# The first residual moved from TensorE and ScalarE to VectorE, with the kernel's calls in a new order

### What does this kernel compute?

```python
def attention(h):                              # h = layernorm(x)
    q, k, v = h @ Wq.T, h @ Wk.T, h @ Wv.T
    q, k = rope(q), rope(k)                    # then split into 16 heads
    k_feat, q_feat = elu(k) + 1, elu(q) + 1
    mem_out = q_feat @ (k_feat.T @ v) / (q_feat @ k_feat.sum(rows))
    attn = softmax(q @ k.T / 4) @ v
    g = sigmoid(gate)
    return (g * mem_out + (1 - g) * attn) @ Wo.T
def ffn(h):                                    # W1, W3: 1024 x 256, W2: 256 x 1024
    return fwht(silu(h @ W1.T) * (h @ W3.T)) @ W2.T
x = x + attention(layernorm(x))                # the first residual
x = x + ffn(layernorm(x))                      # the second residual
```

### Which lines change?

`residual_in` and `evac_x2` are gone. The output projection starts its bank itself, and a new VectorE call, `first_residual`, adds that bank to `xs` in place; the second layer norm's statistics then read `xs` instead of PSUM. The q and k products (`project_qk`) issue the four matmuls with the high part of the activations first and wait for the low part only ahead of the last two. The lists of calls of all engines are in a new order, of which a part is shown; the output of batch 0 is stored ahead of the seventh load of maxima.

```diff
@@ SyncE
-            for k in range(5, 7):
-                load_max(k)
+            load_max(5)
+            store(0)
+            load_max(6)
...
@@ ScalarE
-            def evac_x2(b):
-                act.wait_ge(ln_stats, TT * (LN[(2, b)] + 1))
-                act.activation(xs[:, b], pv_bank[:], ACT.Copy).then_inc(x2_s, 1)
...
@@ VectorE
                 else:
-                    dve.wait_ge(wo_ps, b + 1)
-                src = xs[:, b] if which == 1 else pv_bank
+                    dve.wait_ge(x2_s, b + 1)
...
-                    dve.bn_stats(stats[:, tt, :], src[:, tt, :]).then_inc(ln_stats, 1)
+                    dve.bn_stats(stats[:, tt, :], xs[:, b, tt, :]).then_inc(ln_stats, 1)
...
+            def first_residual(b):
+                dve.wait_ge(wo_ps, b + 1)
+                dve.tensor_tensor(xs[:, b], xs[:, b], pv_bank[:], ALU.add).then_inc(x2_s, 1)
...
@@ VectorE's list from batch 0's combination on (cut)
             combine(0, 1)
             features(2)
             row_maximum(24)
+            first_residual(0)
+            row_maximum(25)
             ln_statistics(3)
-            for k in range(25, 27):
+            memory_strips(2)
+            row_maximum(26)
+            ln_normalise(3)
+            row_maximum(27)
+            ln_statistics(4)
+            low_h2T(0)
+            for k in range(28, 30):
                 row_maximum(k)
-            ln_normalise(3)
-            for k in range(27, 30):
+            ln_normalise(4)
+            weights(1, 0)
+            ffn_gate(0)
+            for k in range(30, 32):
                 row_maximum(k)
-            low_h2T(0)
-            ln_statistics(4)
-            memory_strips(2)
-            row_maximum(30)
-            weights(1, 0)
-            row_maximum(31)
-            ln_normalise(4)
-            ffn_gate(0)
...
@@ TensorE
             def project_qk(b, part):
                 pe.wait_ge(hT_hi_s, b + 1)
-                pe.wait_ge(hT_lo_s, b + 1)
...
                 for k in range(DC):
-                    mm = three(bank[:, m, :], (wqkv_hi[:, m, k, cols], wqkv_lo[:, m, k, cols]),
-                               (hT_hi[:, k, :], hT_lo[:, k, :]), k == 0, k == DC - 1)
+                    for w in (wqkv_hi, wqkv_lo):
+                        pe.matmul(bank[:, m, :], w[:, m, k, cols], hT_hi[:, k, :], start=(k == 0 and w is wqkv_hi), stop=False)
+                pe.wait_ge(hT_lo_s, b + 1)
+                for k in range(DC):
+                    mm = pe.matmul(bank[:, m, :], wqkv_hi[:, m, k, cols], hT_lo[:, k, :], start=False, stop=(k == DC - 1))
...
-            def residual_in(b):
-
-                bank = claim(pv_bank)
-                for tt in range(TT):
-
-                    pe.matmul(bank[:, tt, :], ident, xs[:, b, tt, :], start=(tt == 0), stop=False, skip_group_check=True)
-
             def project_out(b, pair):
...
-                bank = pv_bank
+                bank = claim(pv_bank) if pair == 0 else pv_bank
                 for tt in range(TT):
                     mm = pe.matmul(bank[:, tt, :], att[:, 2 * pair, tt * P:tt * P + P], wo[:, pair, :],
-                                   start=False, stop=(pair == 1), skip_group_check=True)
+                                   start=(pair == 0 and tt == 0), stop=(pair == 1), skip_group_check=True)
...
@@ TensorE's list around the first output projection (cut)
             for k in range(0, 2):
                 read_memory(1, k)
-            residual_in(0)
-            project_v(2, 0)
             project_out(0, 0)
-            project_v(2, 1)
-            shifted(16)
+            for k in range(0, 2):
+                project_v(2, k)
             score(24)
-            shifted(17)
+            for k in range(16, 18):
+                shifted(k)
             project_out(0, 1)
-            shifted(18)
-            score(25)
-            shifted(19)
             transpose_features(2)
...
```

More of the change, by code:

```diff
@@ L475, in load_first_k @@
                                   src[:, 0, 1, :].bitcast(F32)).then_inc(stack_in[0], 16)
-            for k in range(0, 2):
[L478 to L483, removed]
+            split_wqkv(0)
+            evac_hT(0)
+            for k in range(1, 3):
+                split_wqkv(k)
+            split_signs()
+            for k in range(0, 2):
+                split_w2_raw(k)
             split_parts(0, 0)
@@ L536, in _ @@
             ffn_tanh(0)
-            evac_att(1, 0)
-            split_parts(2, 1)
+            split_w2()
             for k in range(0, 2):
                 evac_lin(2, k)
+            ffn_tanh(1)
             split_hid(0)
+            evac_att(1, 0)
             evac_hT(3)
             split_max(3)
-            for k in range(1, 3):
-                ffn_tanh(k)
+            split_parts(2, 1)
+            ffn_tanh(2)
             split_hid(1)
-            for k in range(24, 27):
+            for k in range(24, 28):
@@ L561, in _ @@
             evac_att(1, 1)
             ffn_tanh(5)
+            split_hid(4)
             for k in range(32, 34):
                 exp_head(k)
-            exp_elu(3)
[L566 to L576, removed]
+            split_parts(3, 0)
@@ L577, in _ @@
+            ffn_tanh(6)
+            exp_head(34)
+            ffn_tanh(7)
+            exp_head(35)
+            split_hid(5)
+            for k in range(36, 39):
+                exp_head(k)
+            split_hid(6)
+            evac_h2T(1)
+            exp_head(39)
+            ffn_tanh(8)
+            exp_elu(3)
+            evac_att(2, 0)
+            split_max(5)
+            ffn_tanh(9)
             split_hid(7)
+            evac_v(3)
+            ffn_tanh(10)
+            split_hid(8)
@@ L578, in _ @@
             split_parts(3, 1)
[L579 to L584, removed]
+            split_hid(9)
             evac_kfT(3)
-            ffn_tanh(10)
-            for k in range(40, 43):
+            for k in range(40, 45):
                 exp_head(k)
[L589 to L592, removed]
+            split_max(6)
@@ L593, in _ @@
             split_hid(10)
-            exp_head(45)
-            split_max(6)
-            exp_head(46)
             ffn_tanh(11)
+            for k in range(45, 47):
+                exp_head(k)
+            split_hid(11)
             exp_head(47)
+            evac_att(2, 1)
+            exp_head(48)
             for k in range(12, 14):
                 ffn_tanh(k)
[L601 to L604, removed]
+            exp_head(49)
@@ L605, in _ @@
+            for k in range(12, 14):
+                split_hid(k)
+            exp_head(50)
             ffn_tanh(14)
-            exp_head(49)
+            exp_head(51)
             ffn_tanh(15)
[L608 to L611, removed]
             for k in range(52, 54):
                 exp_head(k)
-            evac_x2(2)
-            split_hid(15)
+            evac_h2T(2)
             exp_head(54)
-            evac_h2T(2)
@@ L618, in _ @@
-            evac_lin(3, 0)
+            for k in range(14, 16):
+                split_hid(k)
             exp_head(55)
             evac_att(3, 0)
-            ffn_tanh(16)
+            for k in range(16, 18):
+                ffn_tanh(k)
             split_max(7)
-            evac_lin(3, 1)
-            ffn_tanh(17)
-            split_hid(16)
+            evac_lin(3, 0)
             ffn_tanh(18)
-            split_hid(17)
+            for k in range(16, 18):
+                split_hid(k)
             for k in range(56, 58):
@@ L629, in _ @@
                 exp_head(k)
+            evac_lin(3, 1)
+            exp_head(58)
+            ffn_tanh(19)
+            for k in range(59, 61):
+                exp_head(k)
             split_hid(18)
-            ffn_tanh(19)
-            for k in range(58, 61):
+            exp_head(61)
+            ffn_tanh(20)
+            for k in range(62, 64):
                 exp_head(k)
-            ffn_tanh(20)
+            evac_att(3, 1)
             split_hid(19)
-            for k in range(61, 64):
-                exp_head(k)
@@ L638, in _ @@
[L638 to L642, removed]
             for k in range(21, 23):
+                ffn_tanh(k)
+            for k in range(20, 23):
                 split_hid(k)
@@ L735, in _ @@
                 w2_raw_low(k)
-            for k in range(0, 4):
+            for k in range(0, 2):
                 wide_low(0, k)
[L738 to L741, removed]
+            wide_low(1, 0)
+            for k in range(2, 4):
+                wide_low(0, k)
+            wide_low(1, 1)
+            rope_sums(1, 0)
+            wide_low(1, 2)
+            rope_sums(1, 1)
             low_part(1, 0)
             ln_power(2)
[L744 to L747, removed]
+            wide_low(1, 3)
+            butterfly(pool, 0)
+            norm_linear(0)
             low_part(1, 1)
-            norm_linear(0)
+            butterfly(pool, 1)
             for k in range(0, 2):
@@ L752, in _ @@
             negative_part(2)
+            low_part(2, 0)
+            for k in range(3, 5):
```

(295 more changed lines are left out.)

264 lines of the change are left out of this document (100 added, 164 removed).

### What did one profiled run look like?

The page is one execution under the profiler, slowest core; times in us unless marked ns, Lnnn a source line. Parts: engine busy times, 40 slices in busy tenths (PEclk is TensorE's granted clock), DMA queues, the critical chain, the costliest instruction groups (busy, mean ns, idle before and its releaser), DMA issues.

```text
span 197.8 us, 4093 instructions
## 1 busy us (share of the span) xinstructions
PE 182.5 (92%) x1480; PEld 161.7 (82%) x1480; DVE 156.5 (79%) x315; ACT 99.2 (50%) x199; POOL 89.7 (45%) x83
## 2 busy tenths in 40 slices
PE   7896999979997699999996999999999999989993
PEld 3494799947866597999786989979987997979993
DVE  7499988999999989879788899877596594761661
ACT  3441872953687180627764633745464476133340
POOL 7848094999489033141577420342050143043342
PEclk9999799999999799999999999999999999999999
DMA  5995431341032006000330140014000210000101
GB/s 174 344 410 173 112 103 49 118 134 34 0 88 81 0 3 163 0 10 1 82 86 0 51 116 3 0 36 133 2 3 0 70 43 2 0 3 0 55 3 53
DMA packets 12768, 13.54 MB, mean 68 GB/s; under 512 B 1516, under 2 KB 11980, under 8 KB 12748
## 3 DMA queue, kind: packets, MB, share of 16 engines
q1 hardware_dynamic: 11356, 12.10, 20.0%
q10 hardware_dynamic: 1392, 1.19, 2.1%
HBM read 5.71 MB, written 1.05 MB: 34 GB/s over the span
## 4 chain that ended last, share of the span: by engine, by line
PE 65%; DVE 18%; issue 11%; POOL 3%; ACT 1%; DVEq 0%; POOLq 0%; ACTq 0%
PE score_bank L1300 7%; PE score_bank L1193 7%; PE down_bank L1322 6%; PE exp_bank L1300 6%; PE score_bank L1353 5%; PE exp_bank L1212 5%; DVE xn L830 4%; DVE rowmax_pad L846 4%; PE pv_bank L1227 4%; PE score_bank L1304 3%; PE down_bank L1326 3%; PE exp_bank L1304 3%; DVE ginv L921 2%; DVE prod L857 2%; PE pv_bank L1278 2%
## 5 line engine op out<-in xcount | busy, mean ns | idle before, releaser
L703 POOL TENSOR_TENSOR hid_lo<-wide_raw,hid_hi 128x256 fp32r<-128x256 f32 x32 | 24.1, 760 | 58.0 <-ACT hid_hi L438 57.9
L846 DVE TENSOR_REDUCE rowmax_pad<-score_bank 128x2 f32<-128x512 f32 x64 | 42.1, 684 | 6.5 <-PE score_bank L1193 6.2
L404 ACT ACTIVATE prob<-exp_bank 128x512 f32<-128x512 f32 x48 | 27.6, 599 | 15.7 <-PE exp_bank L1212 15.5
L1193 PE MATMUL score_bank<-k_stack,q_stack 128*128 128x256 f32 x128 | 26.1, 300 | 0.2
L1212 PE MATMUL exp_bank<-q_stack,k_stack 128*128 128x256 f32 x128 | 25.9, 300 | 0.2 <-ACT prob L404 0.2
L1193 PEld LDWEIGHTS score_bank<-k_stack,q_stack 128*128 128x128 f32 x128 | 19.4, 193 | 2.4 <-DVE rowmax_pad L846 1.2
L1300 PE MATMUL score_bank<-h2T_hi,w_hi 128*128 128x256 f32 x80 | 21.4, 291 | 0.0
L1212 PEld LDWEIGHTS exp_bank<-q_stack,k_stack 128*128 128x128 f32 x128 | 19.7, 194 | 1.0 <-ACT prob L404 0.6
L1300 PE MATMUL score_bank<-h2T_hi,w_lo 128*128 128x256 f32 x80 | 20.5, 280 | 0.0
L438 ACT ACTIVATE hid_hi<-wide_raw 128x256 fp32r<-128x256 f32 x32 | 13.2, 416 | 12.4 <-DVE wide_raw L956 9.0
L1322 PE MATMUL down_bank<-w_hi,hid_hi 128*128 128x256 f32 x64 | 16.9, 287 | 0.0
(11 more groups left out here) (150 smaller groups left out, 493.0 us busy)
## 6 DMA issues: line engine op xcount, KB each, us to landing
q_stack<-part_hi SPq DMA_DIRECT2D x16, 128.0 KB
k_stack<-part_hi SPq DMA_DIRECT2D x14, 128.0 KB
xs<-in_x SPq DMA_DIRECT2D x4, 256.0 KB, 3.1
prob<-in_w2T SPq DMA_DIRECT2D x1, 1024.0 KB, 9.6
wide_raw<-in_w1T SPq DMA_DIRECT2D x1, 1024.0 KB, 11.7
wide_raw<-in_w3T SPq DMA_DIRECT2D x1, 1024.0 KB, 12.7
q_stack<-part_lo SPq DMA_DIRECT2D x8, 128.0 KB
out_y<-xs SPq DMA_DIRECT2D x8, 128.0 KB, 1.8
```

The lines of the kernel that those rows point to most:

```text
L404: act.activation(prob_of(n), exp_bank[n % 2][:], ACT.Exp, scale=SCALE).then_inc(prob_s, 1)
L703: pool.tensor_tensor(hid_lo[:, n % 3, :], ffn_work[n % 3], hid_hi[:, n % 3, :].bitcast(F32), ALU.subtract).then_inc(hid_lo_s, 1)
L846: dve.tensor_reduce(rowmax[g % 2][:, h, :], score_bank[n % 2][:], AX.X, ALU.max).then_inc(rowmax_s, 1)
L1193: mm = pe.matmul(bank[:, tt, :], q_stack[:, h, tt * P:tt * P + P], k_stack[:, h, :], start=True, stop=True)
```

### How long did it take before?

| | |
|---|---|
| median of 3 executions | 198.59 us (198.5 to 199.67) |
| the profiled execution: its own time, its span | 199.61 us, 197.8 us |
| TensorE matmuls, busy | 182.5 us (92%), 1480 instructions |
| VectorE, busy | 156.5 us (79%), 315 |
| ScalarE, busy | 99.2 us (50%), 199 |
| GpSimd, busy | 89.7 us (45%), 83 |
| chain that ended last | PE 65%, DVE 18%, issue 11%, POOL 3%, ACT 1% |

### Faster or slower?

The edit saved 5.8% of the run time.

The kernel after took 187.52 us (186.57 to 187.9), the kernel before beside it 198.6 us: a ratio of 0.9423, 95% interval 0.9375 to 0.9472, or 11.1 us less. The predicted range began at 193.0 us.

The account below looks back on a forecast made before the run. VectorE was taken as the fuller engine up to about 70 us, TensorE as the bound later. The terms -2.6 + 1.1 - 0.5 - 0.3 = -2.3 us gave 196.3 us, range 193.0 to 199.5.

Parts of the forecast that it names:

- the new order was put at minus 0.3 us: Calls of all engines: their new order, held impossible to cost call by call, was to save 0.3 us.
- TensorE's 3.2 us wait for VectorE's transpose: Ahead of an output projection in the first part, where VectorE was read as the fuller engine: 3.2 us.
- The identity products at minus 2.6 us: TensorE: 16 identity matmuls worth 3.4 us go; three batches counted, the first waits for VectorE anyhow: minus 2.6 us.
- plus 1.1 us for the addition: VectorE's addition ahead of second layer norm statistics: 0.7 us near 65 us, 0.4 us at the last norm.
- The late wait for the low rows at minus 0.5 us: q and k products begin up to 0.69 us sooner per batch: minus 0.5 us in all.
- The way to the other side: VectorE near full to 70 us; moved calls and longer norm open two more TensorE waits: 201 us; slower by over 1% 0.17.

### Why was the prediction wrong?

**Main cause.** The new order of calls made most of the gain, not the arithmetic moved between engines. With the new order alone the kernel took 190.46 us against 199.2 us before, 8.7 of the 11.1 us. The largest single piece found in it is the place of one GpSimd call, the 4.56 us subtraction for the low part of W2. With that call and the ScalarE copy ahead of it put back into the kernel after, the time rose from 187.5 to 193.0 us; with that call alone moved in the kernel before, it fell from 199.2 to 196.6 us. In its old place the call holds up a VectorE product of two SBUF operands until the call ends (3.77 us in the kernel before and 3.79 us with the call put back, 0.17 us without it). TensorE stands still behind that product and then runs for some microseconds at a granted clock of 0.50.

**The step that failed: the new order was put at minus 0.3 us.** The prediction said that the order can't be costed call by call, and gave it a token. It had named TensorE's 3.2 us wait for VectorE's transpose and read it as VectorE being full, so as a state that stays. The chain of the kernel before had the answer in one piece (start us, us, what):

```profile
61.02 3.79 DVE ginv L921
```

That is a 128x16 product; the seven others of its kind averaged 0.3 us ((5.9 - 3.77)/7 from its group's row). A full engine runs many calls; here one call lasted. In the kernel after VectorE is fuller still from 60 to 70 us, 9.89 us of ten, and TensorE doesn't wait for it there. The diff moved the GpSimd call that ends with the long product. Moving that call alone in the kernel before gave 196.6 us, 2.6 us less, already many times the 0.3 us.

**The identity products at minus 2.6 us, with plus 1.1 us for the addition: near only in the new order.** The prediction took the products off TensorE's time and held that in the later batches, but for the last norm, TensorE has work ready while VectorE adds. In the old order it hadn't enough. There this exchange alone, of identity products and copy for VectorE's addition, made the kernel slower, 201.5 against 199.7 us before beside it. The 0.69 us addition lengthened TensorE's waits at the second norms of batches 1 and 3 by about 0.7 us each, and new waits of 1.0 and 0.2 us came up ahead of two projections, where the identity products had stood. In the new order TensorE has work ready at three of the four second norms (at the last one it waits 0.46 us with the identity products still there, 0.13 us after), and there the two smaller parts together give 2.4 to 2.9 us, where the prediction had 2.0 us. The addition's own duration, 0.69 us, was right.

**The late wait for the low rows at minus 0.5 us: not seen.** The q and k products were to begin on the high rows while VectorE still makes the low ones. With this and without it the residual change in the old order took 201.52 us. The first batch's products did start 0.76 us sooner, but what follows them only 0.04 us sooner, as they then waited for weights. In the new order the late wait wasn't run by itself.

**The way to the other side was right in part.** The prediction gave 201 us if the moved calls with a longer layer norm opened two more waits like the 3.2 us one on a VectorE that is near full up to 70 us. A longer layer norm did lengthen waits in the old order, at 201.5 us; but these waits are of 0.2 to 0.7 us more, with one new one of 1.0 us, and most of them lie behind 100 us, and the moved calls took waits away. That the two figures are so near is in part luck.

**What stays open.** The order's gain beyond the W2 subtraction is 3 to 6 us: 8.7 less the 5.5 us that putting the subtraction back cost, or less the 2.6 us that moving it alone gave. The 5.5 us hold about 1 us of waiting for a second GpSimd subtraction that came to stand right behind it, and what ScalarE's copy of W2 cost, which isn't separated. TensorE's waits at the second norms of batches 1 and 2, 1.57 and 0.38 us before, are gone with the new order; but one of its moves tried with that of the subtraction, VectorE's features out of a layer norm's middle, gave nothing (197.0 against 196.6 us), since a new wait of 0.63 us came up 6 us behind the one that was shortened. Which calls make up that rest was not found.

### What carries over to other kernels?

Before a reordering is called uncostable, look in the chain for one instruction that lasts many times its group's usual time, and see which instruction on another engine ends at the same moment: if the diff moves that one, the order has a price. A wait on a "full" engine can be one blocked call. Work taken off the bounding engine pays only where that engine has ready work: the same exchange of identity products for a VectorE addition cost 1.3% in one order and belonged to a gain of 2.4 to 2.9 us in the other.

### What did the runs show of the hardware?

- A VectorE product of two SBUF operands started beneath a 4.57 us GpSimd subtraction lasted until 0.03 to 0.06 us after that one's end, in three kernels (3.77, 2.77 and 3.79 us, against 0.17 to 0.19 us free). The trace books this as VectorE busy time, not as a wait. VectorE operations with an operand in PSUM kept 0.41 and 0.42 us beneath the same subtraction. The Trainium skill's page "SBUF — State Buffer", section "SBUF: two separate sides", has the rule of the shared port pair, and these rows agree with it.
- Not every GpSimd call that reads SBUF held VectorE off to its end. In the kernel before a GpSimd minimum (TENSOR_SCALAR) of 128x1024 elements ran from 57.46 to 60.23 us. Beneath it the 128x16 product ended 1.06 us behind that call's start, and two products of 128x256 on SBUF operands took their usual 0.42 us:

```profile
57.99 0.53 DVE L921 TENSOR_TENSOR ginv<-inv,gate 128x16 f32<-128x16 f32 x1
58.56 0.42 DVE L932 TENSOR_TENSOR narrow_raw<-narrow_raw,ginv 128x256 f32<-128x256 f32 x1
59.02 0.42 DVE L936 TENSOR_TENSOR narrow_raw<-narrow_raw 128x256 f32<-128x256 f32 x1
```

  So the agreement above is not one for every GpSimd call; why this one differs isn't shown.
- It goes the other way too: GpSimd's reciprocal root of 128x2 elements took 1.64 us where VectorE worked on 128x1024 SBUF operands (first row, the kernel before), and 0.72 us with that call moved away (second row):

```profile
103.97 1.64 POOL L678 TENSOR_TENSOR rstd<-var_eps,mhalf 128x2 f32<-128x2 f32 x1 [1.48 <-DVE var_eps L820]
```

```profile
101.68 0.72 POOL L678 TENSOR_TENSOR rstd<-var_eps,mhalf 128x2 f32<-128x2 f32 x1 [1.49 <-DVE var_eps L820]
```

- After a standstill of TensorE of 3.8 us the granted clock was 0.50 in the three stretches from 64 to 70 us, though TensorE was busy for the last four of those microseconds; in the kernel after, without the standstill, it was 1.00 there. The fall doesn't come in every execution: in three of fourteen of the kernel before, taken beside the later runs, the mean granted clock was 1.0, and they took 198.07 to 198.19 us.
